# Seven low-half splits of expert weights move from VectorE to GpSimd

### What does this kernel compute?

```python
# attention part, for each of 8 batches: Q, K, V, a 256x256 matrix of K and V, residual, layer norm
probs = softmax(flat @ gate_W); topk_w, topk_idx = top_k(probs, 2)
out = 0.5 * gelu(flat @ shared_W + shared_b)
for e in range(8):
    h = gelu(flat @ W1[e] + b1[e])            # W1: (8, 256, 1024)
    out = out + combine[:, e:e+1] * (h @ W2[e] + b2[e])   # W2: (8, 1024, 256)
```

### Which lines change?

For experts 0 to 6 of the order of preparation, GpSimd forms the low half of the second matrix: first the staged weights are multiplied by the scale in place, in float32, then the high half is subtracted and the float16 result written. The two operations are tied by a new semaphore. The first two experts come before GpSimd's table work; each later one stands between the second and the third pair of a batch's stores. VectorE keeps all first matrices and the second matrix of expert 7. Its function waits for the earlier experts' low halves.

```diff
+            def w2_lows(i):                     # GpSimd
+                g.wait_ge(w2_high, i + 1)
+                settle(g)
+                g.tensor_scalar(staged(i, 1), staged(i, 1), escl[:, 1:2], None, ALU.mult).then_inc(w2_scaled, 1)
+                g.wait_ge(w2_scaled, i + 1)
+                g.tensor_tensor(w2_part(slot(i), 1), staged(i, 1), w2_part(slot(i), 0), ALU.subtract).then_inc(w2_low, 1)
+
+            w2_lows(0)
+            w2_lows(1)
             g.wait_ge(table_init, 16)
...
                 g.wait_ge(mix_ps, b + 3)
                 write_slots(b, 1)
+                if b + 2 < E - 1:
+                    w2_lows(b + 2)
                 g.wait_ge(z_ps, b + 3)
                 write_slots(b, 2)
...
             def w2_lows(i):                     # VectorE
                 v.wait_ge(w2_high, i + 1)
+                v.wait_ge(w2_low, i)
...
                 if i is not None:
-                    w2_lows(i)
                     w1_lows(i)
                 if mixing is not None:
                     mixT_out(mixing)
```

More of the change, by code:

```diff
@@ L276, in sandwich @@
         back = sem("back")
+        w2_scaled = sem("w2_scaled")
         xb_ready = sem("xb_ready")
```

### Where does the old version spend its time?

How to read it: one execution, slowest core, us unless ns; L and a number is a source line. 1 busy time by engine, 2 the same in 40 slices (tenths; PEclk the granted TensorE clock), 3 DMA queues, 4 the chain that set the end, 5 groups by cost and what they waited for, 6 DMA issues and landing times.

```text
span 741.5 us, 17194 instructions
## 1 busy us (share of the span) xinstructions
PE 634.2 (86%) x5151; PEld 542.6 (73%) x5151; DVE 455.6 (61%) x1243; ACT 460.7 (62%) x880; POOL 298.9 (40%) x390
## 2 busy tenths in 40 slices
PE   4778888787767898987979999999999998999930
PEld 3667677676656787865758898999899887888820
DVE  5469899998886555422436544444444456687677
ACT  2557766765744765533635676676666545888965
POOL 4000335653347222644743343343344563534421
PEclk9889999999998999988989999999999999999975
DMA  7553665451354221111112212222121496433557
GB/s 252 178 193 132 190 197 147 139 172 59 120 201 138 76 103 46 51 37 58 53 30 87 88 52 73 80 87 66 51 59 45 91 199 127 83 69 59 116 163 141
DMA packets 46601, 79.87 MB, mean 108 GB/s; under 512 B 17906, under 2 KB 31540, under 8 KB 46132
## 3 DMA queue, kind: packets, MB, share of 16 engines
q1 hardware_dynamic: 33956, 47.17, 19.9%
q0 software_dynamic: 12560, 31.60, 18.0%
HBM read 48.97 MB, written 29.78 MB: 106 GB/s over the span
## 4 chain that ended last, share of the span: by engine, by line
PE 56%; DVE 20%; issue 10%; ACT 8%; DMA 2%; another core or an unknown queue 2%; POOL 1%; ACTq 1%; DVEq 1%; POOLq 0%
PE banks L481 14%; PE banks L482 14%; PE banks L483 14%; PE banks L920 3%; ACT X L1390 3%; PE banks L855 2%; DVE W L1644 2%; DMA X<-y_rows 2%; PE banks L988 2%; DVE W L1648 1%; PE banks L874 1%; DVE st L1917 1%; PE banks L878 1%; PE banks L903 1%
## 5 line engine op out<-in xcount | busy, mean ns | idle before, releaser
L1390 ACT ACTIVATE X<-banks,b1T,tab 128x256 f32<-128x256 f32 x312 | 157.3, 553 | 152.3 <-PE banks L483 109.1
L481 PE MATMUL banks<-X,W 128*128 128x256 f16 x624 | 173.6, 278 | 11.0 <-DVE X L1867 9.5
L757 POOL DMA_INDIRECT y_rows<-X,tb x78 | 86.8, 1113 | 232.9 <-DVE X L1883 219.1
L1860 DVE SCALAR_TENSOR_TENSOR stage<-X,tab,stage 128x512 f16<-128x512 f32 x156 | 114.5, 749 | 104.9 <-ACT stage L1395 78.7
L481 PE MATMUL banks<-W,stage 128*128 x624 | 172.7, 277 | 6.2 <-issue 4.7
L482 PE MATMUL banks<-W,stage 128*128 x624 | 172.7, 277 | 5.1 <-issue 4.8
L483 PE MATMUL banks<-W,stage 128*128 x624 | 172.8, 277 | 3.9 <-issue 3.6
L482 PE MATMUL banks<-X,W 128*128 128x256 f16 x624 | 173.5, 278 | 0.4 <-issue 0.4
L483 PE MATMUL banks<-X,W 128*128 128x256 f16 x624 | 173.2, 278 | 0.0
L1395 ACT ACTIVATE stage<-X,tab 128x512 f16<-128x512 f32 x156 | 112.6, 722 | 11.3 <-ACT X L1390 7.2
L746 POOL DMA_INDIRECT X<-xf_rows,tb x78 | 84.0, 1076 | 33.2 <-issue 25.6
(11 more groups left out here) (283 smaller groups left out, 999.2 us busy)
## 6 DMA issues: line engine op xcount, KB each, us to landing
stage<-in_L_ffn_W SPq DMA_DIRECT2D x10, 1024.0 KB
W<-in_L_ffn_W SPq DMA_DIRECT2D x6, 1024.0 KB, 8.7
X<-in_L_attn_x SPq DMA_DIRECT2D x8, 512.0 KB, 5.9
out<-X SPq DMA_DIRECT2D x8, 512.0 KB
xf_rows<-zone SPq DMA_DIRECT2D x8, 512.0 KB
u_rows<-b2b SPq DMA_DIRECT2D x8, 512.0 KB
X<-y_rows POOLq DMA_DIRECT2D x8, 512.0 KB, 5.6
away<-W SPq DMA_DIRECT2D x1, 2048.0 KB, 7.4
```

The lines of the kernel that those rows point to most:

```text
L481: pe.matmul(o, lh, rh, start=first, stop=False)
L757: g.indirect_dma_start(out=y_rows, out_offset=bass.IndirectOffsetOnAxis(ap=tb[:, j % ROWS, h, 1:2], axis=0), in_=y32[:, j % 2 * HALVES + h ...
L1390: a.activation(h32[:, m % 2, r * BT:(r + 1) * BT], PS[m][:, r * BT:(r + 1) * BT], ACT.Gelu, bias=b1T[:, bass.ds(e * NH + 2 * m + r, 1)], s ...
L1860: v.scalar_tensor_tensor(o[1], src, tab[:, 1, bass.ds(e, 1)], o[0], ALU.mult, ALU.subtract).then_inc(h_low, 1)
```

### What were the times without the change?

| what | value |
| --- | --- |
| time, median of 3 runs | 744.6 us (743.34 to 746.38) |
| the profiled execution: time / span | 743.34 us / 741.5 us |
| granted TensorE clock, mean | 0.947 |
| busy: TensorE, ScalarE, VectorE, GpSimd | 634.2, 460.7, 455.6, 298.9 us |
| low halves of second matrices on VectorE (L1648) | 8 of 2.34 us each, the first at 40.3 us, the last at 238.4 us |
| chain that ended last, share of VectorE | 20%, of it L1644 and L1648 2% each on the page |

### Did it help?

The edit cost 2.5% of the run time.

The changed kernel took 763.2 us (756.1 to 766.8, 12 runs) beside 744.5 us (739.2 to 746.4, 12 runs): a ratio of 1.0252, 95% interval 1.0217 to 1.0288, that is some 19 us slower. The profiled executions have spans of 763.7 and 741.5 us. The experiments were run on two chips, each beside the kernel before on the same chip; in one of them two of ten executions count as slow and are left out of its ratio.

What follows compares the result with a forecast made beforehand. The prediction took the first 205 us to be bound by latency, a chain through TensorE, ScalarE and VectorE; a net loss of 1.35 us for each of seven experts gave 744.6 + 9.4 = 754 us, range 743 to 766 us.

Steps and rivals of the forecast that it cites:

- the upper end of the sum: Over seven experts' steps in the first stage: the net loss of 1 to 2 us each, taken at 2 us.
- Little of what leaves VectorE lies on the path: VectorE's seven operations of 2.34 us: one step gains about 0.4 us, since the next low half waits for ScalarE.
- the best case: First stage: the engines hardly meet, each step keeps 0.4 to 1.2 us, 739.5 us; chance of over 0.5% faster 0.14.
- The two engines hold each other at SBUF: GpSimd's scaling and subtraction beside VectorE's two-input operations: reads block each other, making a net loss of 1 to 2 us.
- The scaling takes at most 2.5 us: GpSimd's scaling of a second matrix: at most 2.5 us, four times 621 ns for 512 elements.
- the hold of "up to 2 us": VectorE's low half of the first matrix: the scaling starts shortly before it and holds it for up to 2 us.
- The subtraction takes about 4 us: GpSimd's subtraction for the low half: 3.5 us or more at some 1.7 ns an element, taken as 4 us.
- held the choice of experts as foreseen: VectorE's two-input operations of the expert choice, ahead of its next step: held by GpSimd's subtraction, no separate size given.
- 1 to 2 us net for each expert: Each of seven experts' steps in the first stage: holds less gains lose 1 to 2 us, 1.35 us in the mean.

### Why was the prediction right in its direction and short in its size?

The prediction said 754 us (743 to 766) for a kernel of 744.6 us; measured were 763.2 us beside 744.5 us. The direction was right and the time lies in the range, but the forecast loss of 9.4 us was half of the measured 19 us. That the range held is in part luck: even the upper end of the sum, 2 us for each of seven experts, gives only 758.6 us, and the 2.7 us for each that were measured lie outside it.

The main cause of the outcome: GpSimd's scaling, an operation that reads SBUF, runs just when VectorE forms the first matrix's low half from two SBUF inputs, and that operation, which TensorE's next products wait for, took 3.2 to 5.5 us instead of 2.35 us, 14.8 us more over seven steps. With GpSimd's two operations replaced by fills of about the same length, which only write, it took 2.35 us again and the kernel 1.0039 times that of before instead of 1.0252. With only the subtraction replaced by fills, the kernel took 1.0195 times that of before, beside 1.0226 for the change on the same chip. So the scaling's holds, with what follows from them, make some 1.6% (11.5 us), the subtraction's some 0.3%.

- *Little of what leaves VectorE lies on the path* (0.4 us in one step that was looked at, some 5 us over all seven in the best case). Right: with one short fill per expert on GpSimd, the kernel took 0.992 times that of before, some 6 us less. The page of before also gives the second matrices' low halves (L1648) 1% of the chain that ended last, not the 2% of the table at the head.
- *The two engines hold each other at SBUF, because a store of GpSimd that began inside a VectorE operation ended 0.83 us after it.* Right as a mechanism for arithmetic on GpSimd; no run varied the store. The Trainium skill, page "SBUF — State Buffer", section "Who interferes with whom", says that a VectorE operation with two SBUF inputs contends with a GpSimd operation that reads SBUF, and not with one that only writes it. The trace agrees: 4.68 us beside the scaling, 2.35 us beside the fills.
- *The scaling takes at most 2.5 us, four times 621 ns of a one-input operation over 512 elements.* Wrong, and the step that failed most plainly: it took 5.44 to 5.47 us in all seven steps. With that the hold of "up to 2 us" was too small; it was more than 2 us in five of the seven steps, 3.1 us in one of them. The Trainium skill, page "GPSIMD Engine Reference", section "4.1 Engine selection", calls one-input work on GpSimd roughly line-rate; the trace differs, with 2.7 ns an element, beside 0.9 ns for a fill of the same area.
- *The subtraction takes about 4 us.* Right: 4.26 us. It held the choice of experts as foreseen (1.63 us instead of 0.19 us), but that was nearly free: with the subtraction replaced by fills it took 0.19 us again, and the kernel 2.3 us less in all.
- *1 to 2 us net for each expert.* Too small: 2.7 us were measured. The held operation alone does not exceed the forecast: with the subtraction replaced by fills, two steps at TensorE's full clock lost 0.2 us each to the same steps before. What the sum left out is TensorE's clock. Behind most of the gaps of 2 to 3 us the granted clock of the next products was 0.68 in the mean, and they took 5.41 us instead of 3.72 us. Two steps where that happened took 30.4 us instead of 25.5 us; 3.4 us of this are two stretches of products at the lower clock, and 1.5 us are left for the hold. The Trainium skill, page "TensorE: Matmul & The Clock Gate", "Part 1: The HAM clock gate", says that the engine's default state is throttled and activity releases the throttle; the trace agrees in the main, with 0.68 behind a gap of 2.25 us and 1.00 in the busy stretch ahead of it, though behind another gap of about that length it stayed at 1.00.
- What comes late on GpSimd was left out as well. In the change ScalarE waited 1.52 us for the low half of the sixth expert before it could overwrite a staging area. With fills of 9.2 us per expert the kernel took some 9 us more than with one fill of 1.8 us, though in neither was the first matrix's low half held.

How many of the 19 us are the clock's was not settled. Idle products put into TensorE's gap kept the clock up in the trace, but cost time themselves, and the kernel took 752.0 us with them, beside 753.0 us without.

### What carries over to other kernels?

Before an elementwise operation goes to GpSimd, look at which VectorE operations with two SBUF inputs will run at the same moment, and whether anything waits for them; here 16.4 us taken from VectorE came back as 14.8 us of holding on one operation of the path. An operation that is held counts as busy, so compare the mean duration of the same line in both profiles, not the busy time. A wait of 2 us ahead of TensorE can cost once more as a lower clock behind it (here 1.69 us in each of two stretches of a step), so read the granted clock of the stretch behind each new gap.

### What did the runs show of the hardware that was not expected?

- Scaling 128x2048 float32 in place took GpSimd 5.46 us; a fill of the same area took 1.85 us (three in 5.55 us); subtracting with two inputs and a float16 result took 4.26 us. The one-input operation was the slowest.
- The held operation ended 0.42 or 0.43 us after the scaling in all seven steps (the first four: 45.31 after 44.88, 72.73 after 72.31, 101.54 after 101.11, 132.08 after 131.66), though it began 0.4 to 2.7 us after the scaling and needs 2.35 us alone. Had it been blocked for the whole of the scaling, it would have ended 2.35 us after it. The Trainium skill, page "SBUF — State Buffer", section "SBUF: two separate sides", says that whichever of the two starts first gets the shared pair of ports for the whole instruction and that the other fully blocks; by these spans it does not, or the scaling gives the port up 1.9 us before its recorded end. A held operation of 0.19 us ended 0.06 us after the subtraction (76.71 after 76.65).
- A gap of about the same length left TensorE's clock full in one step and lowered it in another: 0.68 behind 2.24 us and 1.00 behind 2.14 us, in one run.
